# Normalised tiles turned by DMA transposes instead of TensorE, in a two-layer graph kernel on one core

## What was changed

The four transposes on TensorE are gone. ScalarE casts `h1` itself to `h1_hi`, VectorE subtracts to get `h1_lo`, and SyncE turns each of the two f16 tiles with a transposing DMA into `h1t_hi` and `h1t_lo`. Part A runs five entries ahead (`FIRST = 5`), not four, so a fifth entry's first product is made before the loop. Stores and loads are of one entry each, mixed with the transposing DMAs on the same queue.

```diff
+FIRST = 5
...
+        h1_hi = [carve("two", N // 2, F16) for _ in range(2)]
+        h1_lo = [carve("two", N // 2, F16) for _ in range(2)]
...
-        XW_FIRST = (WB, YB, TB, VB)
-        Y_FIRST = (GG, XB, GG, XB)
+        XW_FIRST = (WB, YB, TB, VB, XB)
+        Y_FIRST = (GG, YB, GG, YB, GG)
...
-            def store(g):
-                slot = g % (RING // G)
-                src = xr[:, slot * G * N:(slot + 1) * G * N] if isinstance(g, int) else xr[:, bass.ds(slot * (G * N), G * N)]
-                dst = out_of_group[g] if isinstance(g, int) else out_of_group[bass.ds(g, 1)].rearrange("o l j n -> (o l) j n")
-                sp.dma_start(dst, src.rearrange("p (j n) -> p j n", j=G)).then_inc(out_st, 16)
-
-            for i in range(0, (NG - 4) // 2):
-                for half in range(2):
-                    g = i * 2 + half
-                    sp.wait_ge(o_ok, g * G + G)
-                    store(g)
-                    sp.wait_ge(out_st, g * 16 + 16)
-                    sp.wait_ge(x_in[half], i * 16 + (NG // 2 + 2) * 16)
-                    load(g + 4, half)
-            for g in range(NG - 4, NG - 1):
-                sp.wait_ge(o_ok, g * G + G)
-                store(g)
+            def transpose_h1(b):
+
+                group, js = b // G, slice(b % G * P, (b % G + 1) * P)
+                wait(sp, turned[b % 2], 32 * (b // 2))
+                if group >= 2:
+                    sp.wait_ge(g_mm[1], (group - 1) * G)
+                sp.wait_ge(h1hi_ok, b + 1)
+                sp.dma_start_transpose(h1t_hi[group % 2][:, :, js], h1_hi[b % 2]).then_inc(turned[b % 2], 16)
+                sp.wait_ge(h1lo_ok, b + 1)
+                sp.dma_start_transpose(h1t_lo[group % 2][:, :, js], h1_lo[b % 2]).then_inc(turned[b % 2], 16)
+
+            def store(b):
+                sp.wait_ge(o_ok, b + 1)
+                sp.dma_start(out[b], x_tile(b)).then_inc(st[b % G], 16)
+
+            def load_entry(b):
+                sp.wait_ge(st[b % G], 16 * (b // G - 3))
+                sp.dma_start(x_tile(b), x[b]).then_inc(ld[b % G], 16)
+
+            for b in range(FIRST - 1):
+                transpose_h1(b)
+            for g in range(NG + 1):
+                for j in range(G):
+                    stored = (g - 2) * G + j
+                    if stored >= 0:
+                        store(stored)
+                    b = g * G + j + FIRST - 1
+                    if b < B:
+                        transpose_h1(b)
+                    if stored >= 0 and stored + RING < B:
+                        load_entry(stored + RING)
             for j in range(G):
-                b = (NG - 1) * G + j
-                sp.wait_ge(o_ok, b + 1)
-                sp.dma_start(out[b], x_tile(b)).then_inc(out_st, 16)
-            sp.wait_ge(out_st, (NG - 1 + G) * 16)
+                store((NG - 1) * G + j)
+            for j in range(G):
+                sp.wait_ge(st[j], NG * 16)
...
+            def make_h(b):
+                j = b % G
+                if b >= RING:
+                    act.wait_ge(ld[j], 16 * (b // G - RING // G + 1))
+                elif j == 0:
+                    act.wait_ge(x_in[b // G % 2], (NG // 2 + b // G // 2 + 1) * 16)
...
-                    b = (g + 1) * G + j
+                    b = g * G + j + FIRST
+                    A = b < B
...
             def make_h1(b, j):
                 act.wait_ge(nmr2_ok, b + 1)
-                wait(act, tr_mm, b - 1)
+                wait(act, h1lo_ok, b - 1)
                 settle(act)
                 sc.activation(h1[j % 2], x_tile(b), ACT.Relu, bias=nmr2, scale=rstd2).then_inc(h1_ok, 1)
+                act.wait_ge(h1_ok, b + 1)
+                wait(act, turned[b % 2], 32 * (b // 2))
+                sc.copy(h1_hi[b % 2], h1[j % 2]).then_inc(h1hi_ok, 1)
...
-            def evacuate_tr(b, parity, j):
-                act.wait_ge(tr_mm, b + 1)
-                sc.copy(h1t_hi[1 - parity][:, :, j * P:(j + 1) * P], per_tile(TB[:])).then_inc(trhi_ok, 1)
...
-            def low_tr(b, parity, j):
-                dve.wait_ge(trhi_ok, b + 1)
-                ve.tensor_tensor(h1t_lo[1 - parity][:, :, j * P:(j + 1) * P], per_tile(TB[:]),
-                                 h1t_hi[1 - parity][:, :, j * P:(j + 1) * P], ALU.subtract).then_inc(trlo_ok, 1)
+            def low_h1(b):
+                dve.wait_ge(h1hi_ok, b + 1)
+                wait(dve, turned[b % 2], 32 * (b // 2))
+                ve.tensor_tensor(h1_lo[b % 2], h1[b % 2], h1_hi[b % 2], ALU.subtract).then_inc(h1lo_ok, 1)
...
             product_xw(3, 3)
+            product_xw(4, 0)
...
-            def transpose_h1(b, j):
-                pe.wait_ge(h1_ok, b + 1)
-                wait(pe, trlo_ok, b)
-                for c in range(NC):
-                    last = nc.tensor.transpose(TB[:, c * P:(c + 1) * P], h1[j % 2][:, c * P:(c + 1) * P], ident[:])
-                last.then_inc(tr_mm, 1)
+            def wait_turned(b):
+                pe.wait_ge(turned[b % 2], 32 * (b // 2 + 1))
...
             def step2(g, parity, A, B_, C):
                 for j in range(G):
-                    b = (g + 1) * G + j
+                    b = g * G + j + FIRST
+                    A = b < B
                     if B_:
                         v = g * G + j
+                        wait_turned(v)
                         if j == 0:
-                            pe.wait_ge(trlo_ok, g * G + 1)
                             if C and not (isinstance(g, int) and g == 1):
                                 pe.wait_ge(o_ok, g * G - 2 * G + 1)
                         wait(pe, vlo_ok, v)
@@ -1507,17 +1514,14 @@
                             last = split_product(VB[:], (h1t_hi[parity][:, c, js], h1t_lo[parity][:, c, js]),
                                                  (wvo_hi[:, c, :], wvo_lo[:, c, :]), c == 0, c == NC - 1)
                         last.then_inc(v_mm, 1)
-                    if B_ and j == 0 and not C:
-                        transpose_h1(G - 2, G - 2)
                     if A:
                         if C and j == 0 and not (isinstance(g, int) and g == 1):
                             pe.wait_ge(o_ok, g * G - 2 * G + 3)
-                        product_xw(b, j)
+                        product_xw(b, b % G)
                     if B_:
-                        if j == 0 and not C:
-                            transpose_h1(G - 1, G - 1)
                         if j == 0:
-                            pe.wait_ge(trlo_ok, g * G + G)
+                            wait_turned(v + 2)
+                            wait_turned(v + 3)
                         product_x(g, parity, j, 0)
                         if j:
                             product_y(g, parity, j - 1, 1)
@@ -1536,12 +1540,10 @@
                     if A:
                         if C and j == 0:
                             wait(pe, o_ok, g * G - G)
-                        product_an(b, j)
+                        product_an(b, b % G)
                     if B_:
                         product_y(g, parity, j, 0)
                         product_x(g, parity, j, 1)
-                    if A and j:
-                        transpose_h1(b - 1, j - 1)
                     if C and j == 0:
                         pe.wait_ge(z_ok, g)
                         pe.wait_ge(sym_ok, g)
@@ -1553,22 +1555,18 @@
                         pe.wait_ge(vlo_ok, g * G + G)
                     for j in range(G):
                         js = slice(j * P, (j + 1) * P)
-                        if A and j == 3:
-                            pe.wait_ge(y_ok, b + 1)
+                        if j == 3:
+                            pe.wait_ge(y_ok, min(b + 1, B))
                         split_product(OUT[j][:], (kt_hi[:, js], kt_lo[:, js]),
                                       (vp_hi[1 - parity][:, j, :], vp_lo[1 - parity][:, j, :]), True, True).then_inc(o_mm, 1)
                 if B_:
                     product_y(g, parity, G - 1, 1)
-                if A:
-                    transpose_h1(b, G - 1)
-
 
             product_an(0, 0)
             product_an(1, 1)
             product_an(2, 2)
-            transpose_h1(0, 0)
             product_an(3, 3)
-            transpose_h1(1, 1)
+            product_an(4, 0)
```

More of the change, by code:

```diff
@@ L161, in adj_layers @@
         nmr2 = carve("two", 1)
-        spare = [raw[3][:, j, :].bitcast(F16) for j in range(2)]
+        spare = [raw[3][:, j, :].bitcast(F16) for j in range(FIRST - 2)]
         xw_first = [(xw_hi[0], xw_lo[0]), (xw_hi[1], xw_lo[1])] + [(r[:, 0:N], r[:, N:2 * N]) for r in spare]
@@ L228, in adj_layers @@
         small_in, w_in = sem("small_in"), sem("w_in")
-        out_st = sem("out_st")
+        ld = [sem(f"ld{j}") for j in range(G)]
+        st = [sem(f"st{j}") for j in range(G)]
         consts = sem("consts")
@@ L251, in adj_layers @@
         hf_ok, hhi_ok, hlo_ok, xw_mm, xwhi_ok, xwlo_ok, y_mm, y_ok = map(sem, ("hf_ok", "hhi_ok", "hlo_ok", "xw_mm", "xwhi_ok", "xwlo_ok", "y_mm", "y_ok"))
```

(86 more changed lines are left out.)

## What the kernel has to compute

```python
h = jnp.maximum(_layernorm(x, axis=-1), 0.0)
x = x + _L0_gnn_ref(h, adj, L0_gnn_bias)     # x: (64, 128, 512)
h = jnp.maximum(_layernorm(x, axis=-1), 0.0)
x = x + _L1_gnn_ref(h, adj, L1_gnn_W_lang, L1_gnn_W_grav, L1_gnn_W_V, L1_gnn_W_O, L1_gnn_gate_logit, L1_gnn_log_sigma)
...
# layer 0, once the graph is known
xw = jnp.einsum('nbl,lo->nbo', xn, weight)
out = jnp.einsum('sd,sbl->dbl', An, xw) + bias
...
# layer 1, for each entry
z_l = jnp.einsum('bnd,ed->bne', h, W_lang)
z_g = jnp.einsum('bnd,ed->bne', h, W_grav)
v = jnp.einsum('bnd,ed->bne', h, W_V)
...
K = w_l * K_l + (1.0 - w_l) * K_g
out = jnp.einsum('bnm,bmd->bnd', K, v)
return jnp.einsum('bnd,ed->bne', out, W_O)
```

## The kernel as it stood

| | before |
|---|---|
| time, median of 3 runs (lowest to highest) | 1113.17 us (1111.75 to 1114.04) |
| the profiled execution: time, span | 1111.95 us, 1109.8 us |
| mean granted TensorE clock | 0.975 |
| PE busy | 1014.9 us (91%), x7368 |
| PE weight loads busy | 588.4 us (53%), x7388 |
| DVE busy | 797.9 us (72%), x1733 |
| ACT busy | 559.3 us (50%), x919 |
| POOL busy | 229.7 us (21%), x239 |
| DMA queue of SyncE | 27812 packets, 54.60 MB, 14.4% of 16 engines |

### Its profile

The page is one execution under the profiler, slowest core; times in us unless marked ns, Lnnn a source line. Parts: engine busy times, 40 slices in busy tenths (PEclk is TensorE's granted clock), DMA queues, the critical chain, the costliest instruction groups (busy, mean ns, idle before and its releaser), DMA issues.

```text
span 1109.8 us, 19906 instructions
## 1 busy us (share of the span) xinstructions
PE 1014.9 (91%) x7368; PEld 588.4 (53%) x7388; DVE 797.9 (72%) x1733; ACT 559.3 (50%) x919; POOL 229.7 (21%) x239
## 2 busy tenths in 40 slices
PE   3898998667779999999999999999999999999994
PEld 1454555444535555655555555555555555565552
DVE  7878866999864567667676676767677676767756
ACT  7686775321145454555555454455545455554521
POOL 2554555000311211111121111111111111111100
PEclk9999999989789999999999999999999999999996
DMA  7333720000000002021120202112020210201002
GB/s 260 112 94 108 266 77 1 1 1 1 0 1 2 1 1 77 1 77 39 39 77 1 77 1 77 42 36 77 1 77 1 76 44 34 77 1 39 13 27 76
DMA packets 27908, 55.87 MB, mean 50 GB/s; under 512 B 1061, under 2 KB 1189, under 8 KB 27813
## 3 DMA queue, kind: packets, MB, share of 16 engines
q1 hardware_dynamic: 27812, 54.60, 14.4%
HBM read 37.81 MB, written 16.78 MB: 49 GB/s over the span
## 4 chain that ended last, share of the span: by engine, by line
PE 55%; issue 10%; POOL 2%; DVE 2%; ACT 2%; ACTq 0%; POOLq 0%
PE bank L1242 17%; PE bank L1243 17%; PE bank L1244 17%; PE bank L1492 2%; PE bank L1440 2%; POOL arena L403 1%; ACT arena L686 1%; POOL arena L427 1%; DVE xr L1207 0%; DVE arena L1089 0%; DVE arena L1110 0%; ACT arena L692 0%; ACT arena L545 0%; DVE arena L1185 0%; DVE arena L1161 0%
## 5 line engine op out<-in xcount | busy, mean ns | idle before, releaser
L1242 PE MATMUL bank<-arena 128*128 128x128 f16 (+2 forms) x832 | 195.1, 258 | 6.3 <-DVE arena L1089 3.5
L1243 PE MATMUL bank<-arena 128*128 128x128 f16 (+2 forms) x832 | 194.9, 258 | 0.0
L403 POOL TENSOR_TENSOR arena<-arena 128x512 f16<-128x512 f32 x64 | 79.4, 1241 | 554.4 <-ACT arena L545 491.0
L1244 PE MATMUL bank<-arena 128*128 128x128 f16 (+2 forms) x832 | 190.9, 258 | 0.0
L1089 DVE SCALAR_TENSOR_TENSOR arena<-bank,arena 128x512 f16<-128x512 f32 x128 | 87.9, 686 | 60.6 <-ACT arena L692 60.6
L692 ACT ACTIVATE arena<-bank 128x512 f16<-128x512 f32 x128 | 76.2, 596 | 103.1 <-PE bank L1244 103.0
L679 ACT ACTIVATE arena<-bank,bias_col,undo 128x512 f32<-128x512 f32 x64 | 49.7, 777 | 148.3 <-PE bank L1244 148.3
L1242 PEld LDWEIGHTS bank<-arena 128*128 128x128 f16 x832 | 81.7, 98 | 49.8 <-issue 10.7
L1243 PEld LDWEIGHTS bank<-arena 128*128 128x128 f16 x832 | 81.8, 98 | 35.7 <-issue 1.3
L1242 PE MATMUL bank<-wvo_hi,arena 128*128 128x512 f16 x256 | 97.5, 381 | 0.0
L1243 PE MATMUL bank<-wvo_lo,arena 128*128 128x512 f16 x256 | 97.5, 381 | 0.0
(11 more groups left out here) (259 smaller groups left out, 2244.4 us busy)
## 6 DMA issues: line engine op xcount, KB each, us to landing
xr<-in_x SPq DMA_DIRECT2D x31, 1024.0 KB, 5.4
out_x<-xr SPq DMA_DIRECT2D x15, 1024.0 KB, 4.3
xr<-in_x SPq DMA_DIRECT2D x2, 512.0 KB, 4.2
raw<-in_L_gnn_W_lang SPq DMA_DIRECT2D x1, 1024.0 KB, 7.8
raw<-in_L_gnn_W_grav SPq DMA_DIRECT2D x1, 1024.0 KB, 10.2
raw<-in_L_gnn_W_V SPq DMA_DIRECT2D x1, 1024.0 KB, 13.9
raw<-in_L_gnn_W_O SPq DMA_DIRECT2D x1, 1024.0 KB, 15.5
out_x<-xr SPq DMA_DIRECT2D x4, 256.0 KB, 2.1
```

Of the source, the lines that this page charges most:

```text
L403: gp.tensor_tensor(h_lo[j % 2], hf[j % 2], h_hi[j % 2], ALU.subtract).then_inc(hlo_ok, 1)
L1242: mm(out_, lh, rh, start=start, stop=False, **kw)
L1243: mm(out_, lh, rl_, start=False, stop=False, **kw)
L1244: return mm(out_, ll, rh, start=False, stop=stop, **kw)
```

## On the chip

Run time went up by 1.2%.

| | before | after |
|---|---|---|
| time, median (lowest to highest) | 1112.82 us (1111.75 to 1114.04, 4 runs) | 1125.72 us (1123.75 to 1127.26, 4 runs) |
| ratio, 95% interval | 1 | 1.0115 (1.0095 to 1.0135) |
| the profiled execution's span | 1109.8 us | 1123.2 us |
| mean granted TensorE clock | 0.975 | 0.975 |
| PE busy, instructions | 1014.9 us, x7368 | 988.5 us, x7112 |

The kernel is slower by 12.9 us. TensorE has 26.4 us less work (1014.9 less 988.5), and the span is 13.4 us longer, so it stands idle for some 40 us more.

The account below looks back on a forecast made before the run. The prediction took TensorE to bound the kernel: 1113.2 us less 31 for transposes, less 3 for small waits, plus 6 for longer chains at the loop's start, gave about 1085 us, with a range of 1073 to 1108 us.

Parts of the forecast that it names:

- TensorE bounds the kernel; what leaves its stream shortens it: From 340 to 1060 us TensorE is almost always busy; removing 64 groups of transposes saves 28 to 32 us.
- small waits: TensorE's short waits for h1 ahead of the transposes would go too, an estimated 2 to 5 us for all.
- The two terms, 31 and 3 us: Savings subtracted from 1113.2 us: 31 for the transposes leaving TensorE's stream, 3 for small waits for h1.
- The cast and the subtraction stay, on another operand, so neither becomes the limit: ScalarE's cast and VectorE's subtraction remain; with VectorE about 70% and ScalarE 52% busy, neither would limit the loop.
- the sign: Whether the whole kernel gets faster or slower: chances 0.80 faster, 0.04 within 0.2%, 0.16 slower.
- The transposing transfers: 128 new transfers of 128 KB, expected to hide in the loop, where an entry has about 11 us.
- The rival that I had priced, a dear transfer at 5 or 6 us: Dear transposing transfers in the loop: some 1280 us at 6 us each, about 1150 at 5; chance of slower 0.16.
- The cost at the loop's start: At the loop's start transfers can't hide; longer chains through two transfers add 3 to 8 us once.
- The fifth entry's first half "only moves": The fifth entry's first half, made before the loop, only moves; no term in the sum was given for it.

## Review

### Why the prediction was wrong

The main cause: the new cast and subtraction stand at other places of ScalarE's and VectorE's lists, and TensorE waits for both engines once in each group of four entries. By the trace it waits 1.14 us for a low part of VectorE's and 1.16 us for an evacuation of ScalarE's, where it waited for neither before. That is more than the transposes had cost. With both operations moved back to where their forerunners stood, and the DMA transposes kept, the kernel took 1105.21 us instead of 1125.72, and was faster than the kernel before (1112 us). So the order costs some 20 us, and the change with it put right wins 7.

- **"TensorE bounds the kernel; what leaves its stream shortens it": this step failed.** I took the transposes' 0.44 to 0.50 us a time, 28 to 32 us in all, as a gain, and 2 to 5 us of small waits with them. With 60 of the 64 groups of transposes left out of the old kernel and nothing in their place, it took 1102.77 us against 1111.98: 9 us, a third. A share of busy time of 99.6% says that nothing else held TensorE by then, not how close the next limit was. It was close, mainly at one place: the next group's first product needs a bank that VectorE's output add has to empty, and the transposes filled that gap. Without them TensorE waits 0.94 us there, and 0.24 us more ahead of the first-layer product of the group's last entry; that is 1.2 of the 1.8 us that a group's four transposes had taken. The two terms, 31 and 3 us, should together have been about 9 us.
- **"The cast and the subtraction stay, on another operand, so neither becomes the limit": this failed too, and decided the sign.** I compared busy shares and durations, which indeed hardly changed, and didn't look at where each stands in its engine's list. VectorE's new subtraction `low_h1` now comes before the add that ends an entry's first layer, and pushes it back by 0.60 us. Before, the add began 0.19 us ahead of a GpSimd subtraction; now it begins 0.41 us behind it, isn't served until GpSimd ends, and takes 1.65 us instead of 0.69. With GpSimd's subtraction shortened there the kernel took 1115.42 us, so this collision alone costs some 10 us. With `low_h1` moved back behind the add, and nothing else moved, it took 1113.56 us. The cast, right behind the ReLU, holds up the next evacuation by 0.6 us; moved alone into an idle stretch it gave 1115.99 us.
- **The two effects add.** TensorE's three waits in a group, for the low part, for the evacuation and at the group's start, come to 1.14, 1.16 and 0.34 us in the change, 2.64 in all. Moving `low_h1` takes 0.77 us off (it also raises the one at the start to 0.95), moving the cast 0.66 us, both together 1.43. In time the moves win 12.2 and 9.7 us, and both 20.5; the missing 1.4 us are less than the 3 to 5 us over which the runs of one kernel spread.
- **The transposing transfers: right.** They land 2.5 us after their issue, the DMA share is 0.26, and from 340 us on TensorE waits for none. The rival that I had priced, a dear transfer at 5 or 6 us, did not come. It was the wrong rival for the sign, and its price was worked out wrongly: an entry has 12.05 us in the loop (48.20 by 4) where I took 11, so at 5 us a transfer the 12 us of DMA work would have fitted, and not cost the 65 us that I gave it.
- **The cost at the loop's start: 3 to 8 us allowed, about 3 measured.** TensorE waits 6.8 us at once for a turned tile, where it had waited 2.04 and 1.40 us. From 310 to 345 us it is idle for 7.1 us instead of 3.9.
- **The fifth entry's first half "only moves": nothing speaks against it, and its size isn't shown.** At its third group the changed kernel is 2.6 us late, and what follows its last measured group is 1.9 us shorter than before. The first product with `an_hi` that waits, ahead of the loop, starts at 308.86 us instead of 306.47. But in the kernel with GpSimd's subtraction shortened, whose program is the same up to there, it starts at 307.02, so up to 1.8 us of that differ between executions.

Put together for the loop: of the 49.26 us of a group, 2.6 us are waits (15.89 us idle in 300 us, which are 6.1 groups). Without them the group would take 46.6 us. Before, with its 0.2 us of waits taken off likewise (1.06 us in 300), it took 48.0. That is 1.4 us less, against the 1.8 us that the four transposes' rows give. The gain was there, and 2.6 us of waits consumed it.

The Trainium skill's page "SBUF — State Buffer", section "SBUF: two separate sides", says that VectorE, in an instruction with two SBUF inputs, and GpSimd contend for one pair of ports, that whoever starts first has it for the whole instruction, and that the other is blocked. By that rule, the traces agree both ways: VectorE second, and its add of 0.69 us takes 1.65 us, ending 0.55 us after GpSimd; VectorE first, and GpSimd's subtraction takes 1.51 us where others take 1.16. In the change both happen in a row: VectorE's operation before the add delays the subtraction, and the subtraction then delays the add.

What stays open: with both operations moved back, TensorE still waits 0.25 us ahead of the first-layer product of the group's last entry and 0.96 us at the group's start. In every trace the first of these waits ends 0.10 to 0.11 us after VectorE has made the low part of that product's input, but no run made that low part earlier. Nor was it tried to put the output add ahead of `low_h1` at the group's end.

### What to carry to other kernels

When an engine at 99% loses work, ask at each place where the work stood which wait it had been hiding; the gain is what is left until that wait shows, and a run with the work left out and nothing put in its place measures it. An operation that keeps its engine and its duration can still decide the time by its place in that engine's list: compare the order of the lists, entry by entry, with the time by which each product of theirs is awaited. Where two engines start conflicting operations within a few tenths of a microsecond of each other, a shift of 0.6 us can turn a free overlap into a blocked one.

### What the runs showed of the hardware

A transposing DMA of a 128 x 512 f16 tile within on-chip memory held SyncE's queue for 1.19 us (at most 2.05) and landed in 2.4 to 3.5 us (median 2.5). The kernel with 128 of them had 71,988 packets under 512 B, where there had been 1,061, and a DMA share of 0.26 in mid-loop instead of 0.12. Loads and stores of 256 KB beside them landed in 3.2 us, against 2.1 us for such stores at the end of the kernel before; the two were not compared with all else equal. VectorE's f32 add of two on-chip operands, started 0.41 us after a GpSimd subtraction of 1.51 us, took 1.65 us instead of 0.69, and 0.79 us when the subtraction was cut to 0.66 us. Started 0.19 us ahead of the subtraction it took 0.68 us, and the subtraction 1.51 us instead of 1.16.
